# Experts' first loads, zero rows, slot making and the start of a two-layer graph kernel reordered

**Trace summary.** The page is one execution under the profiler, slowest core; times in us unless marked ns, Lnnn a source line. Parts: engine busy times, 40 slices in busy tenths (PEclk is TensorE's granted clock), DMA queues, the critical chain, the costliest instruction groups (busy, mean ns, idle before and its releaser), DMA issues.

```text
span 3253.3 us, 39165 instructions
## 1 busy us (share of the span) xinstructions
PE 2475.9 (76%) x11905; PEld 1974.8 (61%) x11906; DVE 1165.7 (36%) x2489; ACT 1081.4 (33%) x1985; POOL 593.7 (18%) x482
## 2 busy tenths in 40 slices
PE   0766599989889798864899266787878787944887
PEld 0343588877868677653788144556555565633676
DVE  4333477754544545421000432023232424230111
ACT  2222277756555556511333211021212121112222
POOL 1520011100100101021121000311213121223544
PEclk9877599999898989976899687888878787866999
DMA  3221111110110201033222232312121221043443
GB/s 121 78 73 36 32 41 41 38 59 24 60 37 15 69 29 61 22 110 91 78 65 69 95 124 56 87 40 66 42 65 44 65 53 55 25 104 76 93 82 64
DMA packets 162715, 202.07 MB, mean 62 GB/s; under 512 B 59800, under 2 KB 131119, under 8 KB 162580
## 3 DMA queue, kind: packets, MB, share of 16 engines
q0 software_dynamic: 75168, 89.11, 11.7%
q1 hardware_dynamic: 77312, 102.40, 9.5%
q10 hardware_dynamic: 10100, 8.87, 0.9%
HBM read 108.51 MB, written 93.74 MB: 62 GB/s over the span
## 4 chain that ended last, share of the span: by engine, by line
PE 52%; DMA 20%; another core or an unknown queue 11%; ACT 4%; DVE 4%; SPq 3%; issue 3%; POOL 1%; ACTq 1%; DVEq 0%; POOLq 0%
PE bank L721 48%; DMA agg_rows<-agg_t 15%; PE bank L727 4%; DMA arena<-agg_rows 3%; POOL w_adj L571 1%; SPq L493 1%; ACT arena L1236 1%; ACT t L1126 1%; SPq L397 1%; SPq L486 1%; DMA rows_b<-arena 0%; DMA out_rows<-arena,ids_cur 0%; ACT w_qc L1165 0%; DVE arena L1842 0%
## 5 line engine op out<-in xcount | busy, mean ns | idle before, releaser
L721 PE MATMUL bank<-xg,w_adj 125*125 125x256 f32 (+1 forms) x2500 | 658.4, 402 | 10.8 <-POOLq L72 10.8
L721 PEld LDWEIGHTS bank<-xg,w_adj 125*125 125x125 f32 x2500 | 459.3, 196 | 76.0 <-issue 12.1
L721 PEld LDWEIGHTS bank<-arena,row_hot 128*125 128x125 f32 x3200 | 432.9, 202 | 80.7 <-issue 60.2
L721 PE MATMUL bank<-arena,row_hot 128*125 128x100 f32 x3200 | 439.6, 285 | 41.5 <-remote 19.8
L727 PE MATMUL bank<-ident,arena 125*128 125x125 f32 (+1 forms) x650 | 145.0, 348 | 361.2 <-remote 263.9
L721 PE MATMUL bank<-t,w_h 128*128 128x250 f32 (+1 forms) x1184 | 331.2, 433 | 15.4 <-remote 10.4
L727 PEld LDWEIGHTS bank<-ident,arena 125*128 125x128 f32 (+1 forms) x650 | 88.9, 173 | 414.5 <-issue 409.8
L1164 ACT ACTIVATE w_adj<-bank 125x200 f32<-125x200 f32 x400 | 216.2, 540 | 275.9 <-PE bank L721 267.9
L1523 DVE TENSOR_TENSOR row_hot<-iota_all,arena 128x2000 f32<-128x2000 f32 x100 | 223.8, 2238 | 232.3 <-PE bank L721 226.2
L721 PEld LDWEIGHTS bank<-t,w_h 128*128 128x128 f32 x1184 | 233.3, 202 | 110.4 <-issue 58.6
L721 PE MATMUL bank<-w_adj,arena 128*125 128x256 f32 x1024 | 241.1, 393 | 0.0
(11 more groups left out here) (314 smaller groups left out, 3020.0 us busy)
## 6 DMA issues: line engine op xcount, KB each, us to landing
sorted_in<-pad_rows POOLq DMA_DIRECT2D x16, 878.4 KB, 16.7
arena<-sorted_in SPq DMA_DIRECT2D x49, 251.0 KB
counts<-count_a SPq DMA_DIRECT2D x13, 781.2 KB
count_a<-counts POOLq DMA_DIRECT2D x13, 781.2 KB, 7.8
counts<-w_qc SPq DMA_DIRECT2D x12, 781.2 KB
w_qc<-counts POOLq DMA_DIRECT2D x12, 781.2 KB, 6.3
arena<-rows_b SPq DMA_DIRECT2D x5, 1875.0 KB
w_adj<-in_L_ffn_Wd POOLq DMA_DIRECT2D x8, 1024.0 KB
```

The lines of the kernel that those rows point to most:

```text
L721: return pe.matmul(o, w, r, start=first, stop=last, skip_group_check=not check)
```

**Old kernel.**

| what | us |
|---|---|
| median of 3 runs (range) | 3253.57 (3252.06 to 3257.29) |
| the profiled execution | 3254.87, span 3253.3 |
| TensorE busy | 2475.9 (76%) |
| VectorE / ScalarE / GpSimd busy | 1165.7 / 1081.4 / 593.7 |
| chain that ended last: TensorE / DMA / not known | 52% / 20% / 11% |
| zero rows, 16 stores of 878.4 KB, issue to landing | 16.7 (median) |
| residual rows, one load of 3125 KB, issue to landing | 38.9 |

**Computes.**

```python
xn = _layernorm(x, axis=-1)
x = x + _L0_gnn_ref(xn, src, dst, edge_weight, ...) + _L0_mix_ref(xn[None], ...)[0]
x = x + _L0_ffn_ref(_layernorm(x, axis=-1)[None], ...)[0]
xn = _layernorm(x, axis=-1)
x = x + _L1_gnn_ref(xn, ..., src, dst) + _L1_mix_ref(xn[None], ...)[0]
x = x + _L1_ffn_ref(_layernorm(x, axis=-1)[None], ...)[0]
return x

# graph sum, layer 0 (layer 1: mean over the in-edges, weight, elu)
gathered = support[edge_src] * edge_weight[:, None]
act_neighbor = jax.ops.segment_sum(gathered, edge_dst, num_segments=N_NODES)

# experts, layer 0 (layer 1: top_k of 2, each expert with both matmuls)
H = jax.nn.gelu(xf @ W1 + b1, approximate=False)
probs = jax.nn.softmax((H @ Wg + bg) / TEMP, axis=-1)
assign = jnp.argmax(probs, axis=-1)
out = out + jnp.where(assign == e, probs[:, e] * (H @ Wd[e] + bd[e]), 0.0)   # for every e
```

**Patch.**

- Head: the edge numbers and the tile tables no longer share memory; the norm takes the statistics of all 25 blocks first and one root; ScalarE's queue, not SyncE's, loads the first weights.
- Projection steps: slots are made ahead of the wait for the key sums; slots are turned through two PSUM banks in turn.
- Experts: the first two experts' weights are fetched when the last step has its aggregates, no longer once the graph sums are done; the load of the residual rows (h_big) moves behind expert 0's results.
- Zero rows: SyncE stores 250 rows behind each list's known end, when all positions are known; before, GpSimd stored 875 rows (250 and a step's 625) ahead of the last scatter and waited for them.
- Layer 1's gather: the tail edges of block b are fetched ahead of the adjacency copy for block b + 1.

```diff
 def sorted_rows(layer):                      # SyncE
+    take(sp, tails_known)
+    for e in range(E0):
+        tail = sp.value_load(tail_tab[0:1, e:e + 1], min_val=CAP * e, max_val=CAP * e + N)
+        sp.dma_start(sorted_in[ds(tail, PT), :].rearrange("(i p) d -> p i d", p=B),
+                     pad_rows[:, :].unsqueeze(1).to_broadcast([B, PT // B, D + 1])).then_inc(tails_stored, 16)
+    sp.wait_ge(tails_stored, 16 * E0 * (layer + 1))
     sp.wait_ge(routes_full, layer + 1)
...
 take(sp, tables_made)                        # SyncE, head
 sp.dma_start(tile_min, st_min[:, :]).then_inc(tables_stored, 16)
 sp.dma_start(tile_max, st_max[:, :]).then_inc(tables_stored, 16)
-sp.dma_start(wqkvs[:, :, 0:3 * D], wview(a["L0_mix_W_qkv"])).then_inc(l_w0, 16)
...
 sp.wait_ge(tables_stored, 32)
-take(sp, tables_made)
...
 def gather(layer, b, feat, before):          # GpSimd
     if layer == 0 and b + 2 < NB:
         slots_in(b + 2)
-    if layer == 1 and b + 1 < NB:
-        adjacency_in(b + 1)
...
             bass.IndirectOffsetOnAxis(ap=idx_tail[:, 0:1], axis=0)).then_inc(tail_full, 16)
+    if layer == 1 and b + 1 < NB:
+        adjacency_in(b + 1)
...
     for e in range(E0):                      # expert_results
         results_out(layer, e)
+        if layer == 0 and e == 0:
+            pool.wait_ge(rowx_free, 16)
+            pool.dma_start(h_big, by_part(rows_x)).then_inc(rowx_in, 16)
         if e + 2 < E0:
             expert_w(layer, e + 2)
...
-def zero_tails(layer):
-    take(pool, tails_known)
-    for e in range(E0):
-        tail = pool.value_load(tail_tab[0:1, e:e + 1], min_val=CAP * e, max_val=CAP * e + N - G * B)
-        pool.dma_start(sorted_in[ds(tail, TAIL), :].rearrange("(i p) d -> p i d", p=B),
-                       pad_rows[:, :].unsqueeze(1).to_broadcast([B, TAIL // B, D + 1])).then_inc(tails_stored, 16)
-    pool.wait_ge(tails_stored, 16 * E0 * (layer + 1))
...
 pool.wait_ge(graph_done, 1)
+scatter(1, y_ids)
+take(pool, last_begun)
 for e in range(2):
     expert_w(0, e)
 scatter(1, y_ids)
-zero_tails(0)
-scatter(1, y_ids)
-
-pool.wait_ge(rowx_free, 16)
-pool.dma_start(h_big, by_part(rows_x)).then_inc(rowx_in, 16)
 expert_results(0)
...
 pool.wait_ge(graph_done, 2)
+take(pool, last_begun)
 for e in range(2):
     expert_w(1, e)
-zero_tails(1)
 scatter(2, r_ids)
...
+slot_ps = ((ps_agg, agg_full, agg_free), (ps_t[1], t_act[1], t_free[1]))
...
         for i in range(G):                   # turn_slots, TensorE (keep_slots on ScalarE alike)
-            take(pe, agg_free)
+            ps, full, free = slot_ps[(G * g + i) % 2]
+            take(pe, free)
...
+act.dma_start(wqkvs[:, :, 0:3 * D], wview(a["L0_mix_W_qkv"])).then_inc(l_w0, 16)
...
-with act.Fori(0, NS):
-    root(sd[:, :])
+root(sd_all)
...
-dve.wait_ge(tables_stored, 32)               # VectorE, head
-dve.sem_inc(scratch_free, 1)
-dve.sem_inc(tables_made, 1)
 chain.restart()
 for s in range(NS):
     dve.wait_ge(step_got[s], 16)
-    for i in range(G):
-        last = dve.bn_stats(bn6[:, i, :], x_big[:, s * G + i, :])
...
+    for b in range(G * s, G * s + G):
+        last = dve.bn_stats(bn_all[:, b, :], x_big[:, b, :])
...
+chain(ts(sd_all, mv_all[:, :, 1], LN_EPS, None, ALU.add))
+root()
+chain(dve.reciprocal(rs_all, sd_all))
...
+    make_slots(CSR.get(s, ()))               # attend0, VectorE
     take(dve, k4_used)
-    make_slots(CSR.get(s, ()))
...
 def routes():
+    chain(dve.tensor_copy(tail_tab[:, :], cnt[0:1, :]))
+    dve.sem_inc(tails_known, 1)
...
     if not more:                             # last step (layer 1 alike)
-        ends()
+        dve.sem_inc(last_begun, 1)
...
 layer0(NS - 1, 0)
+routes()
 chain(dve.tensor_reduce(inv_out[:, :], deg_all.rearrange("p b (h c) -> p c (b h)", h=2), AX.X, ALU.add))
...
-routes()
 experts(0)
```

More of the change, by code:

```diff
@@ L261, in scratch @@
         def scratch(rows, at, n):
[L262 to L269, removed]
+            return w_adj[0:rows, at:at + n]
+        e_i32 = scratch(TR, 0, TC * B).bitcast(I32)
+        e_f32 = scratch(TR, 1000, TC * B)
+        t_most = scratch(B, 2000, NT)
+        t_msk, t_val, t_min, t_max, t_iot = (scratch(NB, at, NT) for at in (0, 800, 2800, 3600, 4400))
+        bn_all = cut(6400, NB * 6).rearrange("p (b n) -> p b n", n=6)
+        mv_all = cut(6600, NB * 2).rearrange("p (b n) -> p b n", n=2)
+        sd_all, rs_all = cut(6700, NB), cut(6750, NB)
         l_edge, l_w0, l_wh, l_l1, l_c, l_bc, l_b1 = (
@@ L275, in program @@
         const_full = sem("consts_made")
-        tables_made, tables_stored, tables_loaded, tile_iota, scratch_free, tabs_ready = (
+        tables_made, tables_stored, tables_loaded, tile_iota, tabs_ready = (
             sem(n) for n in ("range_tables_made", "range_tables_stored", "range_tables_loaded", "tile_numbers_made",
-                             "edge_rows_free", "block_tables_ready"))
+                             "block_tables_ready"))
         feat0_full, feat0_stored = sem("feat0_made"), sem("feat0_stored")
@@ L296, in program @@
         w_prep, w_prep_ps = sem("weights_prepared"), sem("weights_prepared_ps")
+        last_begun = sem("last_step_begun")
         tail_in, tail_known = sem("tail_edges_loaded"), sem("tail_edges_known")
@@ L562, in _ @@
                     pool.dma_start(marks[k:k + 1, :], pad_rows[0:1, 0:D]).then_inc(y_landed[layer][i], 16)
-            take(pool, scratch_free)
             pool.iota(t_iot, [[1, NT]], base=0, channel_multiplier=0,
                       allow_small_or_imprecise_dtypes=True).then_inc(tile_iota, 1)
-            take(pool, scratch_free)
             take(pool, first_tiles)
@@ L832, in turn_slots @@
                     for i in range(G):
-                        take(pe, agg_free)
+                        ps, full, free = slot_ps[(G * g + i) % 2]
+                        take(pe, free)
                         for n in range(5):
-                            o = ps_agg[:, SL * min(n, 2):SL * min(n, 2) + SL]
+                            o = ps[:, SL * min(n, 2):SL * min(n, 2) + SL]
                             mm(o, slot_src[:, i, n, SL:3 * SL], ident_b[0:B, 0:SL], n < 3, False)
                             last = mm(o, slot_src[:, i, n, 0:2 * SL], ident_b[0:B, SL:2 * SL], False, n in (0, 1, 4))
-                        last.then_inc(agg_full, 1)
+                        last.then_inc(full, 1)
             def hidden(w):
@@ L1191, in keep_slots @@
                         n = G * g + i
-                        take(act, agg_full)
+                        ps, full, free = slot_ps[n % 2]
+                        take(act, full)
                         if n >= 2:
                             act.wait_ge(slot_stored[n % 2], 16 * (n // 2))
-                        chain(act.activation(slot_out[n % 2], ps_agg[:, 0:3 * SL], ACT.Copy))
-                        act.sem_inc(agg_free, 1)
+                        chain(act.activation(slot_out[n % 2], ps[:, 0:3 * SL], ACT.Copy))
+                        act.sem_inc(free, 1)
                         act.dma_start(slots[128 * n:128 * n + 128, :], slot_out[n % 2]).then_inc(slot_stored[n % 2], 16)
@@ L1230, in experts @@
                         chain.restart()
-            with act.Fori(0, NS):
-                root(sd[:, :])
+            act.dma_start(wqkvs[:, :, 0:3 * D], wview(a["L0_mix_W_qkv"])).then_inc(l_w0, 16)
+            act.dma_start(wqkvs[:, :, 3 * D:4 * D], wview(a["L0_gnn_W_self"])).then_inc(l_w0, 16)
+            act.dma_start(wo[:, :, :], wview(a["L0_mix_W_out"])).then_inc(l_w0, 16)
+            act.dma_start(b1_col[:, 0:KC], a["L0_mix_b_qkv"][2 * D:3 * D].rearrange("(c p) -> p c", p=128)).then_inc(l_w0, 16)
+            act.dma_start(bias0[:, 0:3 * D], row(a["L0_mix_b_qkv"])).then_inc(l_w0, 16)
+            act.dma_start(bias0[:, 3 * D:], row(a["L0_gnn_bias"])).then_inc(l_w0, 16)
+            act.dma_start(b_tmp, row(a["L0_mix_b_out"])).then_inc(l_w0, 16)
+            root(sd_all)
             act.wait_ge(most_loaded, 16)
@@ L1445, in _ @@
                 dve.wait_ge(step_got[s], 16)
-                for i in range(G):
-                    last = dve.bn_stats(bn6[:, i, :], x_big[:, s * G + i, :])
+                for b in range(G * s, G * s + G):
+                    last = dve.bn_stats(bn_all[:, b, :], x_big[:, b, :])
                 chain(last)
[L1449 to L1457, removed]
+                for b in range(G * s, G * s + G):
+                    last = dve.bn_aggr(mv_all[:, b, :], bn_all[:, b, :])
+            chain(last)
+            chain(ts(sd_all, mv_all[:, :, 1], LN_EPS, None, ALU.add))
+            root()
+            chain(dve.reciprocal(rs_all, sd_all))
+            for s in range(NS):
+                for b in range(G * s, G * s + G):
+                    last = ts(xg[:, b, 0:D], x_big[:, b, :], mv_all[:, b, 0:1], rs_all[:, b:b + 1], ALU.subtract, ALU.mult)
                 chain(last)
@@ L1782, in routes @@
                 dve.sem_inc(routes_full, 1)
[L1784 to L1788, removed]
```

**Outcome.** The edit saved 2.5% of the run time.

The changed kernel takes 3173.54 us, median of four runs (3165.41 to 3179.16), against 3252.82 us before on the same chip: 79 us less, ratio 0.9753 with a 95% interval of 0.9729 to 0.9776. The profiled execution has a span of 3173.0 us against 3253.3.

A forecast was written before the change was run, and what follows sets the result against it. No one engine bounds the kernel where the change acts; chains of hand-overs keep TensorE waiting. Stage terms 19 + 28 + 16 + 17 + 10 - 10 + 12 + 12 = 104 us off 3253.57 gave about 3150 us, range 3105 to 3192.

The forecast's parts named there:

- Layer 1's gather: Layer 1: tail rows fetched ahead of the adjacency copy take 12 us off the first wait, 12 more over 24 other blocks.
- The head: Kernel start: with tables and edges apart and one root, ScalarE's counting passes begin near 45, not 64.11: 19 us off.
- the last steps: Both layers: expert weights later and zero stores smaller shorten the wait for aggregates by 8 us per layer, 16 together.
- The two gaps in front of the experts: Before the first expert: 17 us off layer 1's 43.34 (zeros beside scatter), 10 off layer 0's 31.84 (no residual load).
- The slots: Projection steps: making slots ahead of the key-sum wait hides TensorE's 6.90 us wait in each step, 28 us off.
- The second bank: Turning of slots in the projection steps: counted as nothing, since each store must still land.
- The forecast's way to a slower kernel: Head and slot gains hide, SyncE zero stores delay both experts' first rows 20 us each, residual load stalls 38.9: 3280 us.
- The residual load: Layer 0: 10 us off the gap before the experts, 10 back as it precedes expert 2's weights and results on its queue.
- The half us for each block of the mixed steps: Layer 1's gather: an estimated 0.5 us off each of the 24 blocks after the first, 12 us in all.

**Why the forecast held in its direction and missed in its size.**

The forecast was 3150 us, 104 us off, from a sum of stage terms; measured were 79 us off, inside its range. The main cause of the gain is that TensorE no longer waits while VectorE makes the slots. The projection steps are 35.8 us shorter, and with the slots made behind the key sums again, and nothing else altered, 29 of these us came back and the kernel took 3205.32 us against 3173.54. The second cause is that a block's tail edges are fetched ahead of the next block's adjacency copy: some 19 us, where layer 1's gather begins, that came back with the old order (3202.57 us). The head brings another 15 us by the two traces (first projection matmuls at 132.94 instead of 147.78) and the last steps 12, which no run isolated.

That the sum held as well as it did is in part luck. The two gaps in front of the experts did not give the 27 us that were forecast. The slots gave 8 us more than forecast, and layer 1's mixed steps were 14 us shorter, which another kernel with the same code in them did not show.

- **The slots, forecast 28 us, measured 36 for their stage, 29 of it by their order.** The mechanism was right: TensorE's wait of 6.8 to 6.9 us in each of four steps fell to between 0.10 and 1.38 us, some 25 us together. The forecast left out the granted clock. After the 6.9 us wait the turning matmuls ran at 0.50 (1.2 GHz), after the short one at 0.97 (2.4 GHz is full): their busy time fell from 2.84 to 1.69 us in one step. What the clock brought in all was not isolated. The second bank, put at nothing, brought no more than some 6 us: with two banks and the old order 29 of the stage's 35.8 us were gone. And 6 us of what the order won were lost again in the adjacency steps of layer 0, so that 24 are left behind them.

- **The gaps between the last ranks and the first expert, forecast 27 us off, measured nothing.** This is the term that was wrong, and it is larger than the whole miss. The forecast took the zero stores to finish beside the last scatter once they were 250 rows instead of 875 and SyncE issued them. They did not. Layer 0's gap went from 31.84 to 35.43 us, layer 1's from 43.34 to 40.31. From GpSimd's queue the 125-partition stores had run at 190 GB/s with 0.76 of the DMA engines busy; from SyncE's queue stores over the same 125 partitions ran at 100 to 104 GB/s with 0.34, and in layer 0 SyncE could read the first list only 21 us after the last scatter was issued. With 256 rows over 128 partitions instead, and else only six rows more room for each list, the stores ran at 202 to 204 GB/s, the gaps fell to 23.63 and 28.28 us and the kernel took 3155.51 us. Those two gaps are within 2 us of what the forecast had counted on (31.84 - 10 and 43.34 - 17). So the idea of the term was right and the bandwidth of the new queue and shape was not looked at. The forecast's way to a slower kernel did name this cost, 20 us for each layer where it was 12, beside a stall of 38.9 us by the residual load where it was 17.65, and gains of the head and slots that hide, which they did not. (Its 3280 us do not follow from its terms: those give 3265 or 3292, by whether the delays are added to the forecast's gaps or to the old ones.)

  The Trainium skill, in "DMA: Bandwidth & Descriptors", section "Why a DMA increments its semaphore by 16 and not by 1", says that a transfer uses the largest number of engines up to 16 that divides the slowest dimension (the first that is not 1) on both sides, with an exception for some copies from GpSimd, which get all 16. By that rule our estimate is 5 of 16 engines, or 0.31, for 125 partitions, and 16 for 128; the measured shares of 0.34 and 0.74 to 0.81 agree with it, and the 0.76 from GpSimd's queue with the exception.

- **The residual load, forecast 10 us off in front and 10 us back in the expert loop, measured about neutral too, with other sizes.** The price in the loop was sized nearly right against the kernel before: a stall of 17.65 us came, a wait of 5.28 us for the second pair went, and the loop grew by 12.1. It came by the route that the forecast named: results issued behind the 3125 KB load on GpSimd's queue landed 33.6 us later. What it saved in front was far more than 10 us once the zero stores were on SyncE: with the load put back ahead of the experts the gap was 58.06 us instead of 35.43, the loop 19.8 us shorter, and the kernel took 3181.42 us, which is 2.9 us more by the traces of the two stages and not clear of noise by the times. The saving does not show against the kernel before because the slow zero stores took it up.

- **The head, forecast 19 us, measured 15.** The passes of ScalarE began at 48.78, not at the estimated 45. The second and third load of x took SyncE 8.42 and 9.24 us to issue, against 3.08 and 5.01 before, so the tile tables, which stand behind the loads, were stored from 30.65 instead of 21.20. The first weights are now issued from ScalarE's queue at that time and are the likely cause; no run shows it.

- **The last steps, forecast 16 us, measured 12.** The waits for the aggregates fell from 19.16 to 14.60 and from 22.69 to 15.05 us. Without the expert weights and zero stores beside them they still take that long. That those cost the 4.6 and 7.6 us before is argued from the order of the transfers; no run isolated it.

- **Layer 1's gather, forecast 24 us, measured 30 by the traces, some 19 of it shown.** The first tail's wait fell from 14.60 to 6.92 us (17.70 with the old order put back), and a block with nothing beside it takes 13.1 us instead of 15.2 with the old order. This part held: forecast 14.5 us, measured 16.4 against the kernel before. The half us for each block of the mixed steps, 9.5 us, is not shown, though 14.0 were measured. A kernel with the same order and 128-partition zero stores took 734.8 us for the mixed steps, as long as the kernel before (735.5), against 721.5 here. A step takes either about 153.5 or about 157 us with the same code (granted clocks of 0.86 and 0.84 in the two steps compared), and profiles of the new order show both. The kernel with the old order back lost 29 us by the times, and 15 of its loss by the traces lies in the mixed steps; how much of that the order owns stays open.

What stays open: why a mixed step falls into one or the other of these two times and clocks; whether the new order makes the shorter one more frequent, as both profiles with the old order show only the long one; and the 5 us that the first adjacency gained, at a granted clock of 0.93 instead of 0.73, and the 6 us that the unchanged adjacency loop behind it lost again, which it did not lose with the slots made late.

**What to carry to other kernels.**

Before a store moves to another queue or gets a new shape, read what share of the DMA engines it kept busy where it was and will keep where it goes: a third of the bytes at half the bandwidth, started later, was no gain here. When work is put in the shadow of a matmul stage, count the clock as well as the wait: the stage behind a 6.9 us wait ran at half clock (0.50) and the same stage behind a 1.0 us wait at 0.97. A large load that moves out of one gap takes its queue with it, so look at what is issued behind it there. And when one part is put back, compare the stage that was altered and not only the time: two of the differences here held 6 and 13 us of layer 1's mixed steps, where nothing had been altered.

**What the runs showed of the hardware.**

- The zero stores differ by a factor of two with six rows more for each list: 250 rows over 125 partitions from SyncE's queue ran at 100 to 104 GB/s (DMA share 0.34), 256 rows over 128 partitions at 202 to 204 GB/s (0.74 to 0.81), and 875 rows over 125 partitions from GpSimd's queue at 190 GB/s (0.76).
- A large load from another queue holds such stores back: with the 3125 KB residual load in flight the zero stores of layer 0 held SyncE until 1517.77, 51 us after the first was issued at 1466.80, against 28 us (1466.45 to 1494.40) without it.
- The first small indirect write of results behind that load on GpSimd's queue took 33.6 us to land, against a median of 3.8 us over the kernel's 34.
